# Routing, W2 halves and the first expert tiles of an attention and mixture-of-experts kernel, moved to other places in its order of work

**Profiler page.** How to read it: one execution, slowest core, us unless ns; L and a number is a source line. 1 busy time by engine, 2 the same in 40 slices (tenths; PEclk the granted TensorE clock), 3 DMA queues, 4 the chain that set the end, 5 groups by cost and what they waited for, 6 DMA issues and landing times.

```text
span 499.8 us, 12874 instructions
## 1 busy us (share of the span) xinstructions
PE 394.2 (79%) x3948; PEld 296.7 (59%) x3949; DVE 372.8 (75%) x1024; ACT 335.1 (67%) x638; POOL 329.5 (66%) x312
## 2 busy tenths in 40 slices
PE   2667768999979699989999756458399999999343
PEld 2334346766747466756666546447389898988221
DVE  2687899988889678889988578778936666666474
ACT  3635887877867599867768862658368787887111
POOL 9200134566799656799873887788778777788770
PEclk9986999999999999999999977659889999999855
DMA  6750000600000000000007011143433333331377
GB/s 211 185 71 0 1 1 1 168 5 2 1 1 0 2 1 2 1 2 0 1 1 170 23 39 49 55 115 85 118 101 90 92 87 90 91 86 55 107 247 252
DMA packets 43837, 32.62 MB, mean 65 GB/s; under 512 B 17686, under 2 KB 36905, under 8 KB 43785
## 3 DMA queue, kind: packets, MB, share of 16 engines
q1 hardware_dynamic: 39242, 22.59, 18.4%
q0 software_dynamic: 4544, 9.38, 5.4%
HBM read 18.33 MB, written 13.60 MB: 64 GB/s over the span
## 4 chain that ended last, share of the span: by engine, by line
PE 42%; DVE 24%; ACT 10%; issue 9%; POOL 7%; SPq 3%; DMA 3%; ACTq 0%; POOLq 0%; DVEq 0%
PE MX L684 13%; PE SC L684 11%; PE PV L684 11%; DVE mx L1490 6%; PE PR L684 4%; DVE EL L1513 4%; POOL ybuf L673 2%; POOL zbuf L561 2%; ACT EH L1129 2%; POOL EL L609 2%; DVE QK L1458 2%; PE PR L939 2%; ACT QK L1043 1%; ACT E L1128 1%; DVE VL L1458 1%
## 5 line engine op out<-in xcount | busy, mean ns | idle before, releaser
L1128 ACT ACTIVATE E<-SC 128x512 f32<-128x512 f32 x128 | 77.2, 603 | 45.9 <-PE SC L684 32.4
L673 POOL DMA_INDIRECT ybuf<-QK,yid x78 | 88.2, 1130 | 23.8 <-issue 23.5
L609 POOL TENSOR_TENSOR EL<-E,EH 128x1024 f32 (+1 forms) x31 | 66.0, 2128 | 56.2 <-ACT EH L1129 56.2
L684 PE MATMUL PV<-VH,EH 128*128 128x129 f16 x512 | 97.5, 229 | 3.8 <-DVE TOK L1532 3.8
L684 PE MATMUL SC<-QK 128*128 128x512 f16 x320 | 91.2, 388 | 9.1 <-ACT EH L1129 6.6
L684 PE MATMUL PV<-VH,EL 128*128 128x129 f16 x512 | 97.3, 227 | 0.0
L684 PE MATMUL PV<-VL,EH 128*128 128x128 f16 x512 | 97.2, 225 | 0.0
L1490 DVE TENSOR_REDUCE mx<-MX 128x1 f32<-128x1024 f32 x64 | 78.0, 1219 | 20.2 <-PE MX L684 19.8
L561 POOL DMA_INDIRECT zbuf<-ZZ,posi x64 | 72.3, 1130 | 19.1 <-issue 19.1
L1710 DVE TENSOR_TENSOR EH<-E,EH 128x1024 f16<-128x1024 f32 x39 | 47.8, 1225 | 45.6 <-ACT EH L1043 45.5
L1129 ACT ACTIVATE EH<-SC 128x512 f32 (+1 forms) x128 | 77.6, 606 | 0.0
(11 more groups left out here) (225 smaller groups left out, 840.4 us busy)
## 6 DMA issues: line engine op xcount, KB each, us to landing
EH<-zbuf SPq DMA_DIRECT2D x39, 130.0 KB, 2.4
X<-in_x_dram SPq DMA_DIRECT2D x4, 512.0 KB, 5.1
zbuf<-zer SPq DMA_DIRECT2D x16, 128.0 KB, 4.3
X<-in_L_ffn_W_dram SPq DMA_DIRECT2D x1, 2048.0 KB
EL<-ybuf SPq DMA_DIRECT2D x4, 512.0 KB, 4.6
out_dram<-X SPq DMA_DIRECT2D x8, 256.0 KB, 4.7
ybuf<-QK,yid POOLq DMA_INDIRECT x78, 2.8
W1H<-in_L_ffn_W_dram SPq DMA_DIRECT2D x4, 256.0 KB
```

The costliest lines, as they stand in the source:

```text
L609: nc.gpsimd.tensor_tensor(EL[:, w % 2, ds(i * 2, 2), c], E32h[1], EH[:, w % 2, ds(i * 2, 2), c], ALU.subtract).then_inc(e32_free[1], 1)
L673: nc.gpsimd.indirect_dma_start(out=ybuf, out_offset=bass.IndirectOffsetOnAxis(ap=yid[:, b, q:q + 1], axis=0), in_=y32[:, b, q, :], in_offs ...
L684: return nc.tensor.matmul(o, w, r, start=start, stop=stop)
L1128: nc.scalar.activation(E32h[h][:, p, :], SC[:, p, :], ACT.Exp, scale=sc)
```

**Old kernel.**

| what | value |
| --- | --- |
| time, median of 3 runs | 503.05 us (502.65 to 503.76) |
| the profiled execution: its time, its span | 501.56 us, 499.8 us |
| busy PE, DVE, ACT, POOL | 394.2, 372.8, 335.1, 329.5 us |
| mean granted TensorE clock | 0.918 |
| indirect DMAs to zbuf, to ybuf | 64, 78 |
| chain that ended last | PE 42%, DVE 24%, ACT 10%, issue 9%, POOL 7% |

**Task.**

```python
# non-local block, per batch; xf is 128 x 1024
f = softmax(einsum('nse,net->nst', theta, phi) / sqrt(64)); x = x + proj_w @ (f applied to xf)
t = to_tokens(x)                                    # 4 x 1024 x 128
z = layernorm(t)
t = t + softmax((z @ Wq + bq) @ (z @ Wk + bk).T / sqrt(128)) @ (z @ Wv + bv)
z = layernorm(t)                                    # 4096 tokens
top_w, top_i = top_k(z @ Wg + bg, 2); top_w = softmax(top_w)
for e in range(8):
    h = gelu(z @ W1[e] + b1[e], approximate=False)  # 128 -> 512
    out = out + w_dense[:, e:e+1] * (h @ W2[e] + b2[e])   # 512 -> 128
x = from_tokens(t + out)
```

**Change tried.**

- Batches 0 and 1 are routed inside units 6 and 7: their transposes come two per pair in pairs 0 and 1, the logits of all eight token blocks are read at once in pair 2, `tops` and `picks` follow there, `rank` and `place` in pair 3. Before, `tops` and `picks` of batch 0 stood behind unit 6 and its `place` in pair 0 of unit 7, and batch 1's stood behind unit 7.
- The load of W2 is issued ahead of the rows of unit 7, and W2's halves are made at the end of unit 6 and in unit 7. They lie in the slots of QK that units 6 and 5 leave (`slot`), and the ybuf staging tiles move to EL0 and the third slot, 24 of them instead of 20.
- GpSimd issues two scatters at the end of unit 6 and three, not four, after each low half of unit 7; there the low half comes ahead of the layer norm's split.
- The last batch is turned (`rows_whole`, `logits_whole`) behind the first expert tile's `hidden`, and its `tops`, `picks`, `rank` and `place` fall in tiles 0 to 2.
- The pads' DMAs are issued between the loads of tiles 8 to 15 instead of ahead of them; the last batch's weights are made at the end.

```diff
--- before.py
+++ after.py
@@ -59,7 +59,7 @@
 ROW = 2 * P + 4
 PADS = E + E
 IN_BUFS = 8
-Y_BUFS = 20
+Y_BUFS = 24
 
 
 def build(nc, x, theta_w, phi_w, proj_w, Wk, bk, Wq, bq, Wv, bv, Wg, bg, W1, b1, W2, b2, out):
@@ -170,17 +170,18 @@
 
         W1H = sb("W1H", [P, E * HID], F16)
         W1L = sb("W1L", [P, E * HID], F16)
-        W2HL = EL0.rearrange("p (g k d) -> p g k d", g=E * HC, k=2)
+        QK0 = QK[:].rearrange("p a b c -> p (a b c)")
+        W2HL = QK0[:, 0:8 * S].rearrange("p (g k d) -> p g k d", g=E * HC, k=2)
         W10b = [t[:].bitcast(F32) for t in (W1H, W1L)]
         Xw = X[:].rearrange("p a b -> p (a b)")
         Xg = Xw.rearrange("p (g d) -> p g d", g=E * HC)
         tin = EH0[:, 0:IN_BUFS * 2 * ROW].rearrange("p (b q r) -> p b q r", q=2, r=ROW)
-        zT = EH1[:, 0:4 * TR].rearrange("p (b h r) -> p b h r", b=2, h=2)
+        zT = EH0[:, IN_BUFS * 2 * ROW:IN_BUFS * 2 * ROW + 4 * TR].rearrange("p (b h r) -> p b h r", b=2, h=2)
         hh, hl = (EH1[:, at:at + 2 * HC * TR].rearrange("p (b r) -> p b r", b=2)
                   for at in (4 * TR, 4 * TR + 2 * HC * TR))
         h32 = E32
-        y32 = QK[:].rearrange("p a b c -> p (a b c)").bitcast(F32)[:, 0:Y_BUFS * TR] \
-            .rearrange("p (b q c) -> p b q c", b=Y_BUFS, q=2)
+        y32 = [t.bitcast(F32)[:, TR * b:TR * (b + 1)].rearrange("p (q c) -> p q c", q=2)
+               for t in (EL0, QK0[:, 8 * S:]) for b in range(t.shape[1] // (2 * TR))]
         yid = sb("yid", [P, Y_BUFS, 2], U32)
         VL0 = VL[:].rearrange("p a t c -> p (a t c)")
         half = EL1.shape[1] // 2
...
@@ -286,6 +289,10 @@
 
         STEPS = range(-2, UNITS + 2)
 
+        def slot(u):
+
+            return (0, 2, 1)[u % 3]
+
         def pair_before(s):
 
 
...
@@ -350,7 +358,7 @@
 
         def rank_sums(c):
 
-            return MX[:, HALF:HALF + 2 * E * T] if c in (0, B - 1) else SC[:, 1, 0:2 * E * T]
+            return PR[:, 1, T * E:3 * T * E] if c < 2 else MX[:, HALF:HALF + 2 * E * T]
 
         def mx_base(s):
 
@@ -425,9 +433,13 @@
                 sp.wait_ge(mx_scaled, 2 * m + h + 1)
                 for t in range(PAIRS):
                     c = h * HALF + t * P
-                    sp.dma_start(QL[0:1, m % 3, c:c + P], mx16[:, h, t:t + 1]).then_inc(row_in[h], 16)
+                    sp.dma_start(QL[0:1, slot(m), c:c + P], mx16[:, h, t:t + 1]).then_inc(row_in[h], 16)
 
             for m in range(UNITS):
+                if m == UNITS - 1:
+                    sp.wait_ge(wexp_lo, PAIRS)
+                    sp.dma_start(Xw.rearrange("p (e c d) -> p e c d", e=E, c=HC),
+                                 W2.rearrange("e (c h) d -> h e c d", c=HC)).then_inc(wexp_in, 16)
                 row(m, 0)
                 if m == 2:
                     sp.wait_ge(x_lo, B)
@@ -437,18 +449,12 @@
                 if m == 2:
                     sp.wait_ge(w1_in, 16 * (1 + E))
                     sp.dma_start(Xw[0:1], b1).then_inc(w1_in, 16)
-            sp.wait_ge(wexp_lo, PAIRS)
-            sp.dma_start(Xw.rearrange("p (e c d) -> p e c d", e=E, c=HC),
-                         W2.rearrange("e (c h) d -> h e c d", c=HC)).then_inc(wexp_in, 16)
-
-            def pads():
-
-                sp.wait_ge(pad_ready, 1)
-                for e in range(E):
-                    r = sp.value_load(padrow[0:1, e:e + 1], min_val=e * CAP, max_val=e * CAP + TT * P)
-                    pad = zbuf[ds(r, TR), :].rearrange("(q p) r -> p q r", q=2)
-                    sp.dma_start(pad[:, :, 0:2 * P], zer[:]).then_inc(pad_done, 16)
-                    sp.dma_start(pad[:, :, 2 * P:ROW], padid[:, e].bitcast(F16)).then_inc(pad_done, 16)
+            def pad(e):
+
+                r = sp.value_load(padrow[0:1, e:e + 1], min_val=e * CAP, max_val=e * CAP + TT * P)
+                rows_ = zbuf[ds(r, TR), :].rearrange("(q p) r -> p q r", q=2)
+                sp.dma_start(rows_[:, :, 0:2 * P], zer[:]).then_inc(pad_done, 16)
+                sp.dma_start(rows_[:, :, 2 * P:ROW], padid[:, e].bitcast(F16)).then_inc(pad_done, 16)
 
             def load_tile(j):
 
@@ -487,11 +493,12 @@
                 sp.wait_ge(scattered[c], 16 * 2 * T)
             for j in range(FIRST):
                 load_tile(j)
-            pads()
             sp.wait_ge(table_ready, 4)
             sp.wait_ge(scattered[2], 16 * 2 * T)
+            sp.wait_ge(pad_ready, 1)
             for j in range(FIRST, FIRST + SECOND):
                 load_tile(j)
+                pad(j - FIRST)
             sp.wait_ge(pad_done, 16 * 2 * E)
             sp.wait_ge(table_ready, 6)
             sp.wait_ge(scattered[3], 16 * 2 * T)
@@ -555,13 +562,16 @@
                     .then_inc(picks_made, 1)
                 pool.wait_ge(picks_made, r // 32 + 1)
 
-            def scatter(t):
-
-                for q in range(2):
+            def scatter(first, n):
+
+                for k in range(first, first + n):
+                    t, q = divmod(k, 2)
                     nc.gpsimd.indirect_dma_start(
                         out=zbuf, out_offset=bass.IndirectOffsetOnAxis(ap=posi[:, q, t:t + 1], axis=0),
                         in_=ZZ[:, t, :], in_offset=None).then_inc(scattered[t // T], 16)
 
+            IN_UNIT = 3
+            BEFORE = 2
 
             for s in STEPS:
                 u, a, _, _ = roles(s)
@@ -646,6 +656,12 @@
                             pair(i, (a, i - 1))
                             expert_rows(i)
                         continue
+                    if s == UNITS - 2:
+                        for i in range(1, PAIRS):
+                            pair(i, (a, i - 1))
+                        pool.wait_ge(rows_ready, 1)
+                        scatter(0, BEFORE)
+                        continue
                     with pool.Fori(1, PAIRS) as i:
                         pair(i, None if a is None else (a, i - 1))
                         if s == 5:
@@ -653,17 +669,17 @@
                 else:
 
                     pair(0, before)
+                    scatter(BEFORE, IN_UNIT)
                     for i in range(1, PAIRS):
+                        pair(i, None)
                         split_last(i - 1)
-                        pair(i, None)
-                        if i == 1:
-                            pool.wait_ge(rows_ready, 1)
-                        scatter(2 * i - 2)
-                        scatter(2 * i - 1)
-            for t in range(2 * PAIRS - 2, TT):
-                if t % T == 0:
-                    pool.wait_ge(rows_ready, t // T + 1)
-                scatter(t)
+                        scatter(BEFORE + IN_UNIT * i, IN_UNIT)
+            done_ = BEFORE + IN_UNIT * PAIRS
+            for b in range(B):
+                if b > 0:
+                    pool.wait_ge(rows_ready, b + 1)
+                    done_ = 0
+                scatter(2 * T * b + done_, 2 * T - done_)
 
 
             def put(j):
...
@@ -796,22 +812,23 @@
 
                 def logits(i):
                     bank, o_ = product(v, "logits")
-                    pe.wait_ge(pr_free[bank], used(v, "logits", i) + 1)
+                    if i == 0:
+                        pe.wait_ge(pr_free[bank], uses_before(v, bank) + 1)
+
+                        pe.wait_ge(rank_read, v - UNITS)
 
                     pe.wait_ge(pr_free[0], used(v, "rows", i) + 2)
-                    for q in range(2):
-                        last = router(o_[:, q * E:(q + 1) * E], ds(i * 256 + q * P, P))
-                    last.then_inc(pr_full[bank], 1)
+                    for t in range(2 * i, 2 * i + 2):
+                        last = router(o_[:, t * E:(t + 1) * E], slice(t * P, (t + 1) * P))
+                    if i == PAIRS - 1:
+                        last.then_inc(pr_full[bank], 1)
 
                 def rank(c):
 
                     pe.wait_ge(picked_ready, c + 1)
-                    if c > 0:
-                        pe.wait_ge(sc_free, 2 + 4 * PAIRS * UNITS)
-                        pe.wait_ge(rank_read, c)
+                    if c < 2:
+                        pe.wait_ge(pr_free[1], uses_before(UNITS + c, 1) + 2)
                     else:
-                        pe.wait_ge(mx_free, n_mx + 1)
-                    if c == B - 1:
                         pe.wait_ge(mx_free, n_mx + 3)
                     flat = picked[:].rearrange("p e t -> p (e t)")
                     mm(rank_sums(c)[:, 0:E * T], tri[:], flat, True, True)
@@ -821,7 +838,8 @@
                     for h in range(2):
                         if h == 0:
                             pe.wait_ge(mx_free, n_mx + 1)
-                            pe.wait_ge(rank_read, 1)
+                        elif s > UNITS:
+                            pe.wait_ge(rank_read, B - 1)
                         for t in range(h * PAIRS, (h + 1) * PAIRS):
                             if t % 2 == 0:
 
@@ -833,21 +851,25 @@
                         last.then_inc(mx_full, 1)
 
                 def logits_whole():
-                    bank, o_ = product(v, "logits")
```

(183 more changed lines are left out.)

28 lines of the change are left out of this document (12 added, 16 removed).

**Effect.** Slower: a run takes 1.1% more time than it did.

| what | before | after |
| --- | --- | --- |
| time, median of 10 runs each | 502.85 us (500.86 to 506.21) | 508.84 us (507.05 to 510.46) |
| ratio to before | | 1.0113 (95% interval 1.0085 to 1.014) |
| the profiled execution: its time, its span | 501.56 us, 499.8 us | 506.64 us, 504.9 us |
| busy PE, DVE, ACT, POOL | 394.2, 372.8, 335.1, 329.5 us | 397.2, 376.8, 336.8, 327.0 us |
| mean granted TensorE clock | 0.918 | 0.912 |

What follows compares the result with a forecast made beforehand. GpSimd's 134 indirect DMAs after unit 7's last low half were taken to bound the kernel. 4.3 + 4.7 - 3 = 6 us, plus about 1.5 us from less disturbed scatters, gave 495.5 us, range 491.0 to 500.0.

Steps and rivals of the forecast that it cites:

- What bounds the kernel: From 294.5 us, after unit 7's last low half, GpSimd bounds: 134 indirect DMAs in 191.6 us, 1.43 us each.
- three fewer DMAs: GpSimd after unit 7's last low half: 11 scatters instead of 8 ahead of it, so three fewer follow, 4.3 us gained.
- the rows keep GpSimd fed: GpSimd's scatters of batches 2 and 3: positions ready at 319.0 and 344.0, first used at 326.17 and 350.80, both coming earlier.
- 4.7 us gained: Unit 7: filled GpSimd idle time, three scatters between low halves and later split bring the last low half up to 4.7 us earlier.
- 3 given back: Units 6 and 7: 3 us taken back for added top-2, picks, place and three W2 halves of about 1.2 us.
- The 1.5 us of less disturbed scatters: Last ybuf scatters on GpSimd: an earlier tile loop leaves more of them undisturbed by VectorE, about 1.5 us gained.
- The way to slower: Units 6 and 7 each grow 5 us, last low half slips 10 us, 4.3 come back: 508 us; slower given 0.08.

**Why the prediction was wrong.**

The prediction was 495.5 us (491.0 to 500.0), faster. The kernel took 508.84 us, against 502.85 before.

**What bounds the kernel was right.** After unit 7 GpSimd's indirect DMAs set the end. The chain from the last low half to the last scatter into ybuf accounts for the slowdown in the profile: +2.0 us for the later low half, -4.3 us for three fewer DMAs behind it, +9.3 us of idle time, -2.3 us for slightly cheaper DMAs into zbuf, +4.7 us in all, where the span grew by 5.1 us.

**The step that failed is "the rows keep GpSimd fed".** It said that the positions of batches 2 and 3, which were there 7.1 and 6.8 us ahead of their first use, would both come earlier, so that GpSimd would never run dry. That compared the old dates with the new demand, and took it that tiles started earlier would bring the last batch along. They held it back. The positions of batch 3 came at 355.95 us instead of 344.0, and GpSimd, which asked for them at 346.9, stood idle 9.6 us. This is the main cause of the slowdown. With the last batch alone turned and its logits taken ahead of the first expert tile again, and its top-2, picks, rank and place where they were before, the idle time went and the kernel took 500.07 us, and 499.54 us in a second measurement: 0.5% and 0.7% under the kernel before. The parts of that order were put back together; only ScalarE's wait was also taken away alone.

**How the positions became late.** Three things were put in front of the last batch, and each engine works in its order. ScalarE's copies of tiles 0 and 1 stood ahead of the last layer norm; tile 0 can be loaded only after batch 1's scatters have landed, so ScalarE, free at 325.1 us, waited until 331.21. Tile 0's matmuls, a table load of 1.28 us and a gelu stood ahead of the turning. The picks stood behind tile 1's low half, the place behind tile 2's. The logits came 11.1 us later than before (341.89 against 330.74), the rest added 0.8 us. Freed of the first of these alone, the layer norm ended 5.6 us earlier but the logits came 1.1 us earlier, and GpSimd still stood idle 8.3 us (505.27 us). The Trainium skill says it of the engines in "TensorE: Matmul & The Clock Gate", in the section on the array's architectural detail: ScalarE and VectorE are "strict FIFO". By that rule the trace agrees: 6.08 us of idle time ahead of the copy with a layer norm ready behind it.

**The three fewer DMAs were sized right, and the units were not.** Eleven scatters stood ahead of the last low half, as forecast. But the forecast had this low half 1.7 us earlier than before (4.7 us gained, 3 given back), and it came 2.0 us later; with the stall taken away it still came 1.7 us later, and 2.2 us in the second measurement (294.04 and 294.52 against 292.37). That is 3.4 to 3.9 us, and most of the distance between the 499.5 to 500.1 us measured without the stall and the 495.5 us forecast. The stretch lies in one place, between the second and the third low half of unit 6. Timelines of POOL and DVE after the change, and of POOL before:

```profile
...
251.71 2.12 POOL L619 TENSOR_TENSOR EL<-E,EH 128x1024 f16<-128x1024 f32 x1
...
```

```profile
...
251.92 1.94 DVE L1402 TENSOR_TENSOR gap<-top 128x8 f32<-128x8 f32 x1
...
```

```profile
...
252.16 2.12 POOL L609 TENSOR_TENSOR EL<-E,EH 128x1024 f32 x1
...
259.18 2.13 POOL L609 TENSOR_TENSOR EL<-E,EH 128x1024 f32 x1
...
```

After the change the third starts at 262.39 us. From the second to the third it is 10.68 us instead of 7.02, and 10.66 to 10.70 us in the traces of all six experiments, which left the logits, top-2 and picks of this stretch where they were. What is new in this stretch is batch 0's routing: VectorE read its logits and did its top-2 from 249.87 to 254.09 us, ahead of a maximum, and made its picks behind. One step of it, a subtraction of 128 x 8 numbers, took 1.94 us beside GpSimd's low half and 0.15 us in the kernel before. So unit 6 alone took 3.7 us, more than the 3 us allowed for both units. From there to the last low half it is 32.0 us against 33.2 before, and 30.3 and 31.2 us with the last batch turned first: of the 4.7 us to be gained, 1.2 to 2.9 us net of unit 7's own work. That the top-2 in unit 6 makes the stretch is read from these rows and not tested by a kernel without it. What was tested is other work. With VectorE's place behind the maxima, the maxima came 3.7 us earlier and the time did not fall (508.21 us). With three low halves of W2 out of unit 7, the last low half came 1.5 us earlier, at most 0.9 us of it by the edit, and the time was 499.05 us against 499.54, the same within what was measured. The chain ahead of the last low half shows TensorE's `rank` waiting 4.4 us for VectorE's `picked` in front of the late scores of unit 7; GpSimd stood idle 2.1 us there (1.1 us with the last batch turned first), which bounds what this wait can have cost.

**The 1.5 us of less disturbed scatters did not come.** The prediction took them from an earlier tile loop. The 78 scatters into ybuf took 111.64 us from the first to the last, against 111.63 before; with the last batch turned first they took 114.1 and 110.9 us in the two profiled executions. Nor did the tile loop start earlier: tile 0 waits for batch 1's scatters, the last of which left GpSimd at 325.56 us (325.86 before), and its gelu started at 337.38 us against 335.99 before.

**The way to slower was named with the right time and the wrong reason.** The prediction gave 508 us for units 6 and 7 that grow by 5 us each and a last low half 10 us late. Unit 6 did grow by 3.7 us, unit 7 did not, and the low half was 2.0 us late. The agreement of 508 with 508.84 is an accident: the loss lay 50 us further on.

**The gain that was there.** Without the stall the change is worth 0.5 to 0.7%, against the 1.5% forecast: the fewer DMAs behind unit 7 less what unit 6 takes.

**What to carry to other kernels.**

When an engine is fed without a gap, list everything that it will ask for, with the date at which it is made and the date at which it is asked for, and work out both anew for the changed order. Slack of 7 us read from the old trace is gone as soon as something is put in front of the producer. To start early work whose input is late (here a tile that needs a scatter to land) ahead of short serial work on which the saturated engine depends, on engines that issue in order, puts the wait into the chain that matters. Where a stretch of the program has grown, compare the distances between the same marks in every trace at hand before choosing what to move: here 3.7 us lay between two low halves in all of them, and what was tried lay elsewhere. And an entry of the chain that ended last is worth its length only if no other path is nearly as long: the 5.4 us of the maxima's rows left the chain and nothing was gained.

**What the runs showed of the hardware.**

A short VectorE instruction could take as long as the GpSimd instruction beside it. Timelines of DVE and POOL after the change:

```profile
...
262.42 2.14 DVE L1442 CAST posi<-posf 128x16 uint32<-128x16 f32 x1
...
```

```profile
...
262.39 2.13 POOL L619 TENSOR_TENSOR EL<-E,EH 128x1024 f16<-128x1024 f32 x1
...
```

The cast of 128 x 16 numbers took 2.14 us here and ended within 0.05 us of GpSimd's low half; with GpSimd idle the same cast took 0.17 us (at 355.78 us). The Trainium skill, "SBUF — State Buffer", section "Who interferes with whom", lists casts among the VectorE operations that can take the port pair that VectorE shares with GpSimd, and says of the one that issues second that it "fully blocks". The trace agrees: the cast issued second.

The other way round, VectorE lengthened GpSimd's indirect DMAs. One of 128 rows occupied GpSimd for 0.96 us with 0.30 us to the next one, 1.26 us in all, also where VectorE was busy 9.16 of 11 us (314 to 325 us); the mean of all 131 behind unit 7, without the stall, was 1.41 us. In the tile loop one of the two for each tile took 1.40 us (DVE and POOL after the change):

```profile
...
431.67 1.23 DVE L1754 TENSOR_TENSOR EH<-E,EH 128x1024 f16<-128x1024 f32 x1 [1.01 <-ACT EH L1076]
...
```

```profile
...
431.07 0.96 POOL L689 DMA_INDIRECT ybuf<-QK,yid  x1 [0.30 <-issue]
432.33 1.40 POOL L689 DMA_INDIRECT ybuf<-QK,yid  x1 [0.30 <-issue]
...
```

The one that had begun ahead of VectorE's subtraction kept its 0.96 us; the one that began during it ended 0.83 us behind its end. Of the 42 indirect DMAs above 1.08 us after the change, 40 began during a VectorE instruction with two inputs in SBUF and ended 0.82 to 0.88 us behind its end, so they look held until it was through. This is read from the rows of all 142; no run varied it.

TensorE stood idle 9.15 us ahead of tile 0 after the change. The granted clock was 0.64 from 330 to 340 us and 0.57 from 340 to 345, close to its lower level of 1.2 GHz, and 1.00, the upper level of 2.4 GHz, from 350 to 360. The matmuls of 256 columns with W1's low half took 0.42 us at the first and 0.27 us at the second.
